# Moving low parts behind the norm's tokens, the accumulator's start ahead of the context product, and the gate keys one step later

## What was changed

Five places, in the order of the diff:

- SyncE leaves out the mid and low k parts of the last expert's unit in the turns without latent attention ahead (q = 2 and 3); ScalarE issues those three DMAs, at (6, 1) and (6, 2).
- TensorE's projection of the gate keys goes from (0, 0) to (0, 1), followed by the value projection of expert 1, and then by the gate scores. ScalarE's copy of the keys goes from (0, 0) to (0, 1), ahead of the copy of these values.
- VectorE starts the accumulator (acc = be2 part + h1) ahead of the context product (norm_ctx) at the first step of the last unit, not behind it.
- In the last turn VectorE does half of the second-last accumulation before the statistics of the last second norm, and half behind them.
- GpSimd makes the low part of q at (e, 2), behind its wait for the normed tokens (zs_done), where the low part of k stands, not at (e, 1) behind the power.

```diff
--- before.py
+++ after.py
@@ -413,6 +413,8 @@
                 for part in range(3):
                     for side, parts, stack, ready, arrived in sides:
                         if side and (q, unit) == (0, 0) or side and part and (q, unit) == (0, 1):
+                            continue
+                        if side and part and unit == E and q + EARLY >= NQ:
                             continue
                         sp.wait_ge(ready[part].sem, ready[part].to(through(q, unit)))
                         sp.nop(nofuse=True)
@@ -777,16 +779,16 @@
                             a_q(n, 4)
                             pe.wait_ge(x1T_done.sem, x1T_done.at(q, e - 1))
                             a_k(n, 5)
-                    if e == 0:
-                        if b == 0:
-                            pe.wait_ge(w_done.sem, w_done.at(q, 0))
-                            project(c_["gate_w"], xT[q % 2], 6, keys_done)
-                        if b == 1:
-                            pe.wait_ge(keys_out.sem, keys_out.at(q, 1))
-                            for i in range(G):
-                                m = pe.matmul(psum[0:T, 6, i * E:(i + 1) * E], seq(keysT, i), c_["gate_q"][:, :],
-                                              start=True, stop=True)
-                            m.then_inc(gscore_done.sem, 1)
+                    if (e, b) == (0, 1):
+                        pe.wait_ge(w_done.sem, w_done.at(q, 0))
+                        project(c_["gate_w"], xT[q % 2], 6, keys_done)
+                        pe.wait_ge(q_top.sem, q_top.to(through(q, 3)))
+                        proj_v(q, 1, 4)
+                        pe.wait_ge(keys_out.sem, keys_out.at(q, 1))
+                        for i in range(G):
+                            m = pe.matmul(psum[0:T, 6, i * E:(i + 1) * E], seq(keysT, i), c_["gate_q"][:, :],
+                                          start=True, stop=True)
+                        m.then_inc(gscore_done.sem, 1)
                     if b == 2 and e == 6:
                         pe.wait_ge(gated_done.sem, gated_done.at(q, 1))
                         pe.wait_ge(v_out.sem, v_out.to(through(q, e + 2)))
@@ -812,7 +814,7 @@
                                          5: (catT_out, 1), 6: (rope_mul, 1)}[e]
                             pe.wait_ge(reader.sem, reader.at(n, k))
                         out_proj(q, e, expert_ctx[(e - 1) % 2], "wo", e - 1, 6)
-                    if b == 1 and e + 1 < E:
+                    if b == 1 and 0 < e < E - 1:
                         if e + 2 < E:
                             pe.wait_ge(q_top.sem, q_top.to(through(q, e + 3)))
                         elif ahead:
@@ -1053,11 +1055,11 @@
                 act.wait_ge(z1T_done.sem, z1T_done.at(n, 1))
                 act.activation(xT[n % 2][:, :], bank(i), ACT.Copy).then_inc(xT_done.sem, 1)
 
-            def stack_k(unit, part):
-
-                ready, par = (k_top, k_mid, k_low)[part], parity(0, unit)
-                act.wait_ge(ready.sem, ready.to(through(0, unit)))
-                act.wait_ge(b_done.sem, b_done.to(steps_before(0, unit)))
+            def stack_k(unit, part, q=0):
+
+                ready, par = (k_top, k_mid, k_low)[part], parity(q, unit)
+                act.wait_ge(ready.sem, ready.to(through(q, unit)))
+                act.wait_ge(b_done.sem, b_done.to(steps_before(q, unit)))
                 for i, pair in enumerate(PAIRS):
                     if pair[1] == part:
                         act.dma_start(k_stack[par][i:STACK:len(PAIRS), 0:H * C],
@@ -1138,11 +1140,14 @@
                         if b == 0:
                             top(*after, 0, 4)
                             top(*after, 1, 5)
-                    if b == 1 and e + 1 < E:
+                    if b == 1 and 0 < e < E - 1:
                         v_evac(q, e + 1, 4)
-                    if (e, b) == (0, 0):
+                    if not ahead and e == 6 and b in (1, 2):
+                        stack_k(E, b, q)
+                    if (e, b) == (0, 1):
                         act.wait_ge(keys_done.sem, keys_done.at(q, 1))
                         act.activation(keysT[:, :], bank(6), ACT.Identity, bias=col["gate_b"]).then_inc(keys_out.sem, 1)
+                        v_evac(q, 1, 4)
                     if (e, b) == (0, 2):
                         act.wait_ge(gd_done.sem, gd_done.at(q, 1))
                         act.activation(g_e[0:T, :], g_d[0:T, :], ACT.Exp, scale=GATE_SCALE).then_inc(ge_done.sem, 1)
@@ -1529,11 +1534,6 @@
                         gate_rank()
                     if (e, b) == (2, 0):
                         gate_shares()
-                    if (e, b) == (7, 0):
-                        dve.wait_ge(be2_done.sem, be2_done.at(q, 1))
-                        dve.wait_ge(out_sent.sem, out_sent.at(q, 0))
-                        dve.tensor_tensor(acc[0:T, :], psum[0:T, 6, :], h1_tok[q % 2][0:T, :],
-                                          ALU.add).then_inc(acc_init.sem, 1)
                     if e and b == 1:
                         residual(e - 1)
                         first_norm(e - 1)
@@ -1549,6 +1549,11 @@
                 for i, (qq, unit, b, step) in enumerate(steps):
                     if 0 < i < len(steps) - 1:
                         row_max(*steps[i + 1])
+                    if (unit, b) == (E, 0):
+                        dve.wait_ge(be2_done.sem, be2_done.at(q, 1))
+                        dve.wait_ge(out_sent.sem, out_sent.at(q, 0))
+                        dve.tensor_tensor(acc[0:T, :], psum[0:T, 6, :], h1_tok[q % 2][0:T, :],
+                                          ALU.add).then_inc(acc_init.sem, 1)
                     if i and b == 0:
                         norm_ctx(*steps[i - 1])
                     if b == 3:
@@ -1589,15 +1594,16 @@
                     dve.wait_ge(rstd2_done.sem, rstd2_done.at(q, e + 1))
                     dve.tensor_tensor(rg[0:T, :], rstd[0:T, :], v3(gated)[:, :, e], ALU.mult).then_inc(rg_done.sem, 1)
 
-                def second_add(e):
+                def second_add(e, of=range(G)):
 
                     dve.wait_ge(rg_done.sem, rg_done.at(q, e + 1))
-                    for b in range(G):
+                    for b in of:
                         ins = dve.scalar_tensor_tensor(tok(acc, b), tok(w_tok, b), rg[0:T, b:b + 1], tok(acc, b),
                                                        ALU.mult, ALU.add)
                         if q == NQ - 1 and e == E - 1 and b == G // 2 - 1:
                             ins.then_inc(half_done, 1)
-                    ins.then_inc(acc_done.sem, 1)
+                    if of[-1] == G - 1:
+                        ins.then_inc(acc_done.sem, 1)
 
                 def second_norm_out(e):
 
@@ -1620,9 +1626,9 @@
                         a_norm2_out(n)
                 if not more_turns:
                     second_scale(E - 2)
-                    dve.wait_ge(rg_done.sem, rg_done.at(q, E - 1))
+                    second_add(E - 2, range(G // 2))
                     second_stats(E - 1)
-                    second_add(E - 2)
+                    second_add(E - 2, range(G // 2, G))
                     second_centre(E - 1)
                 if more_turns:
                     one, two = steps_of((following, 1))[:2]
@@ -1708,11 +1714,10 @@
                         rest(pool, *after, 1)
                     if e > 0 and b == 1:
                         power(q, e, G, veps, rstd, veps_done, rstd_done)
-                    if split and b == 1:
-                        low(pool, *after, 0)
                     if e > 0 and b == 2:
                         pool.wait_ge(zs_done.sem, zs_done.at(q, e))
                     if split and b == 2:
+                        low(pool, *after, 0)
                         low(pool, *after, 1)
                     if e < E and b == 2:
                         if e == 0:
```

## The computation

```python
h = layer_of_conv_relu_batchnorm(x)                      # (128, 121, 128)
h = h + mla(_layernorm(h))                               # 8 heads of 16 (+2 rotary), causal
x = _layernorm(h)
keys = x @ gate_Wk.T + gate_bk                           # the gate
gated = top2(softmax(keys @ expert_queries.T * D**-0.5)) # shares of 8 experts
def expert(x, ...):                                      # for each of 8 experts
    q, k, v = split(x @ Wqkv.T + bqkv)
    ctx = softmax(q @ k.T * 16**-0.5) @ v                # 8 heads, 121 tokens
    x1 = _layernorm(x + ctx @ Wo.T + bo) * g1 + be1      # the first norm
    f = gelu(gelu(x1 @ W1.T + bf1) @ W2.T + bf2)
    return _layernorm(x1 + f) * g2 + be2                 # the second norm
h = h + sum_e gated[..., e] * expert_e(x)
```

## The kernel as it stood

| | before |
|---|---|
| median of 3 runs | 876.11 us (875.88 to 878.85) |
| profiled execution, time | 872.83 us |
| profiled execution, span of the slowest core | 871.0 us |
| TensorE busy (matmul) | 825.1 us, 95% |
| VectorE busy | 574.8 us, 66% |
| ScalarE busy | 516.0 us, 59% |
| GpSimd busy | 302.8 us, 35% |
| granted TensorE clock, mean of the eight cores | 0.989 to 0.994 of full speed |

### One profiled run, no edit

The page is one execution under the profiler, slowest core; times in us unless marked ns, Lnnn a source line. Parts: engine busy times, 40 slices in busy tenths (PEclk is TensorE's granted clock), DMA queues, the critical chain, the costliest instruction groups (busy, mean ns, idle before and its releaser), DMA issues.

```text
span 871.0 us, 25386 instructions; the slowest of 8 cores (867.2 to 871.0 us)
## 1 busy us (share of the span) xinstructions
PE 825.1 (95%) x10054; PEld 592.4 (68%) x10054; DVE 574.8 (66%) x1643; ACT 516.0 (59%) x955; POOL 302.8 (35%) x375
## 2 busy tenths in 40 slices
PE   7998898999999999999999999999999999999995
PEld 3455576888885547888885558788844588887552
DVE  3348535886873678987774587876546877764466
ACT  2433446777745566777755666776655667664542
POOL 0003403555530144555510244553212544531011
PEclk9999999999999999999999999999999999998998
DMA  6894405344320033443500143434001335340000
GB/s 159 194 295 153 113 3 139 105 105 119 96 75 2 12 81 89 110 110 101 132 18 1 29 109 82 120 92 131 10 1 52 86 90 133 91 119 2 0 1 12
DMA packets 71652, 73.38 MB, mean 84 GB/s; under 512 B 9222, under 2 KB 68486, under 8 KB 71278
## 3 DMA queue, kind: packets, MB, share of 16 engines
q1 hardware_dynamic: 68798, 70.12, 30.4%
q10 hardware_dynamic: 1584, 1.25, 0.6%
q0 software_dynamic: 1152, 0.38, 0.2%
HBM read 16.45 MB, written 0.99 MB: 20 GB/s over the span
## 4 chain that ended last, share of the span: by engine, by line
PE 65%; DVE 15%; issue 10%; POOL 4%; ACT 2%; DMA 2%; SPq 1%; ACTq 0%; DVEq 0%; POOLq 0%
PE psum L867 12%; PE psum L924 11%; PE psum L578 8%; PE psum L481 6%; PE psum L606 6%; PE psum L523 5%; DVE neg_max L1278 4%; PE psum L558 4%; PE psum L540 4%; PE psum L587 3%; DVE st L1254 3%; POOL rstd L1649 3%; DVE z_tok L1268 2%; PE psum L601 2%; PE psum L593 1%
## 5 line engine op out<-in xcount | busy, mean ns | idle before, releaser
L966 ACT ACTIVATE probs<-psum 121x484 f32<-121x484 f32 x288 | 150.1, 573 | 140.6 <-PE psum L578 118.8
L1278 DVE TENSOR_REDUCE neg_max<-psum 121x8 bf16<-121x968 f32 x144 | 167.2, 1161 | 49.3 <-PE psum L523 37.0
L1649 POOL TENSOR_TENSOR rstd<-veps,minus_half 121x4 f32<-121x4 f32 x64 | 64.6, 1010 | 253.9 <-DVE veps L1263 253.7
L1183 ACT ACTIVATE h1T<-psum,ecols 128x484 f32<-128x484 f32 x128 | 84.1, 663 | 86.9 <-PE psum L867 82.2
L924 PE MATMUL psum<-h1T,w 128*128 128x484 f32 x256 | 123.6, 569 | 0.0
L867 PE MATMUL psum<-x1T,w 128*128 128x484 f32 x256 | 123.6, 571 | 0.0
L540 PE MATMUL psum<-q_stack,k_stack 96*128 96x121 bf16 (+1 forms) x1152 | 109.8, 217 | 0.0
L558 PE MATMUL psum<-ident_b,neg_max 121*128 121x121 bf16 x1104 | 105.4, 218 | 0.2
L523 PE MATMUL psum<-k_stack,q_stack 96*128 96x121 bf16 (+1 forms) x1152 | 87.1, 218 | 16.8 <-DVE neg_max L1278 10.0
L523 PEld LDWEIGHTS psum<-k_stack,q_stack 96*128 96x128 bf16 (+1 forms) x1152 | 69.6, 98 | 47.1 <-issue 24.1
L578 PE MATMUL psum<-probs,v_one 121*32 121x121 f32 x2304 | 88.7, 271 | 0.0
(11 more groups left out here) (178 smaller groups left out, 1373.1 us busy)
## 6 DMA issues: line engine op xcount, KB each, us to landing
q_stack<-q_part SPq DMA_DIRECT2D x216, 121.0 KB, 2.4
k_stack<-k_part SPq DMA_DIRECT2D x207, 121.0 KB, 2.4
x1T<-in_x SPq DMA_DIRECT2D x15, 468.8 KB, 4.8
w<-in_w SPq DMA_DIRECT2D x2, 2048.0 KB, 15.4
k_stack<-k_part ACTq DMA_DIRECT2D x9, 121.0 KB, 3.9
out<-acc SPq DMA_DIRECT2D x3, 242.0 KB
wo<-in_wo SPq DMA_DIRECT2D x1, 512.0 KB, 5.5
bo_rows<-in_bo_rows SPq DMA_DIRECT2D x1, 512.0 KB, 7.1
```

The lines of the kernel that those rows point to most:

```text
L966: act.activation(probs[b % 2][0:T, half * C:(half + 1) * C], psum[0:T, 2 + half, 0:C], ACT.Exp, scale=MLA_SCALE if unit == 0 else EXP_SCAL ...
L1183: act.activation(h1T[:, c * C:(c + 1) * C], bank(c), ACT.Gelu, bias=ecol(f"bf1_{c}", e)).then_inc(gelu1_done.sem, 1)
L1278: dve.tensor_reduce(neg_max[b % 2][0:T, :].rearrange("p (a h) -> p a h", a=2), psum[0:T, 0:2, 0:C].rearrange("p a (h k) -> p a h k", h=HG) ...
L1649: pool.tensor_tensor(dst[0:T, 0:m], src[0:T, 0:m], minus_half[0:T, 0:m], ALU.pow).then_inc(rstd_sig.sem, 1)
```

## Forecast, written ahead of the run

TensorE was taken to bound the kernel (825.1 us busy of 871.0). Gains of 6.5, 2.4, 2.2, 0.9 and 0.5 us sum to 12.5 us; less 1.5 us returned, this gave 865.1 us, range 860.0 to 869.5.

## On the chip

Run time went up by 0.73%.

| | before | after |
|---|---|---|
| median | 876.06 us (6 runs) | 882.73 us (6 runs) |
| ratio | 1 | 1.0073, 95% interval 1.0048 to 1.0098 |
| spans of the eight cores, profiled | 867.2 to 871.0 us | 874.5 to 878.4 us |
| granted TensorE clock, cores | 0.989 to 0.994 | 0.978 to 0.984 |
| TensorE busy, slowest core | 825.1 us | 829.6 us |

The change made the kernel 0.73% slower, where 1.25% faster was forecast. One run of each kernel (996.28 us of before, 924.49 us of after) was disturbed and is left out of the ratio.

A forecast was written before the change was run, and what follows sets the result against it.

The forecast's parts named there:

- three fewer DMAs in SyncE's row make the stack early enough: At the last unit, whose stack comes late twice (2.6 us): relieving SyncE's row of three DMAs gains 2.2 us.
- GpSimd's low part: In the norms: low part of q behind z_tok ends mutual hindering, closing 6.5 of 10.0 us of row-maxima waits.
- The accumulator: Its start holds up the output projection 2.8 us; moving the addition into VectorE's idle time before the context product gains 2.4 us.
- The gate keys: At turn starts: a step later avoids 1.8 us waiting for the last centring; possible key-copy wait leaves 0.9 us net gain.
- The split end: At the end of the last turn: splitting the addition gains half of a 1 us addition, 0.5 us.
- The way to a slower kernel: Later low part of q delays GpSimd in 26 units: TensorE waits 9.5 us against 5 us gains, 880.6 us; slower: 0.03.

## Looking back

### Why the prediction was wrong

The forecast was 865.1 us (860.0 to 869.5), from five gains; the kernel before had 876.11 us in the first runs and 876.06 us beside the changed kernel, and 882.73 us was measured for the changed kernel. Below, a stretch is the time between the starts of two TensorE instructions, as the median of the eight cores in the profiled executions.

**Main cause.** ScalarE issues the last three k DMAs of the last expert in turns 2 and 3, and the last one stands behind the exponentials of step (6, 2): in turn 2 it was issued at 611.77 us, against 608.65 us from SyncE before, with the gate's transposes, the last work ahead of the scores that need it, at 611.07 and 611.14 us. It landed 2.3 us after its issue, against 2.4 us from SyncE. TensorE reaches those scores and waits 2.52 us, and its granted clock then falls to 0.50 (1.2 GHz in place of 2.4 GHz) until about 624 us. With this part alone added to the kernel before, the time rose from 874.36 to 886.15 us; with it alone taken out of the changed kernel, the time was 870.47 us, 0.42% faster than before.

**The step that failed.** I took "three fewer DMAs in SyncE's row make the stack early enough" and put down 2.2 us of gain. I counted SyncE's queue and never asked where ScalarE's instruction stream stands at (6, 2). The rows to read were there: before, SyncE was done at 609.20 us, and ScalarE's exponentials of that step ran from 610.45 to 611.49 us. In place of 2.2 us gained, the waits grew by 2.7 and 1.7 us (turns 2 and 3).

The gain was misread as well. I took the waits for the stack, 2.6 us in two, as both the last unit's. On that core one of 1.39 us stood at 138.71 us, in turn 0, where this part changes nothing; only the other, 1.25 us at 784.67 us, stood at the last unit, in turn 3, and in turn 2 no core waited. And in turn 3 SyncE's queue was not the only reason: its last k part took 3.2 to 4.2 us from issue to landing there, against 2.3 to 2.4 us in turn 2. Why it did is open.

**The second half of that step.** A wait was priced by its length alone. The stretch behind it, from the last expert's first scores to the feed-forward stage, took 20.3 and 20.4 us. With SyncE issuing the whole stack again and all else as changed, it took 15.8 us in both turns: 4.5 and 4.6 us less, and the two together are twice what the waits themselves added. Core 6 of the kernel before showed it already in turn 3: a wait of 1.25 us, and 19.5 us where the other seven took 16.4 us, though core 0 of them had waited 1.5 us. The Trainium skill, "TensorE: Matmul & The Clock Gate", "HAM oscillation — how this bites in real kernels", tells of a kernel in which waits for DMAs made TensorE fall to the low clock again and again; here the trace agrees, with one fall in each of two turns.

**GpSimd's low part: right in its cause, the size partly by chance.** Forecast were 6.5 us, all of them out of the 10.0 us for which TensorE waited for the row maxima. Alone on the kernel before, the later low part took 6.7 us off the attention stages of the four turns, but the waits for the row maxima fell by only 3.5 us, to 6.5 us, and those for z_tok from 1.5 to 0.7 us; the rest stands in no wait that the trace names. With it the time went from 874.36 to 870.18 us; the longest z_tok instruction fell from 1,133 to 350 ns. The Trainium skill, "SBUF — State Buffer", "SBUF: two separate sides", says that VectorE, in a two-port mode or with two inputs in SBUF, and GpSimd share a port pair under an exclusive lock, which the one that starts first holds for its whole instruction. That one instruction of a norm could stretch to 1.13 us beside GpSimd's of 1.10 us, with the median at 0.34 us, agrees with that; in which mode the z_tok instructions run, no run here shows.

**The accumulator: right.** Forecast were 2.4 us. The 2.8 us of waits for it are gone. The stretch of the last unit went from 16.4 to 15.8 us in turns 2 and 3, and with the accumulator and the split end beside the low part, turns 0 and 1 took 0.6 and 0.5 us less than with the low part alone: 2.3 us over four turns. It was not run alone.

**The gate keys: wrong in sign.** Forecast were 0.9 us of gain. The wait of 0.61 us for the previous turn's last centring was visible, but the projection behind it filled time in which the next row maxima were not ready either. TensorE at the start of turn 2, after:

```profile
525.23 0.60 PE L525 MATMUL psum<-k_stack,q_stack 96*128 96x121 bf16 x8 [1.69 <-DVE neg_max L1283]
...
526.53 1.03 PE L608 MATMUL psum<-xT,gate_w 128*128 128x484 f32 x2
527.40 1.04 PE L621 MATMUL psum<-wv,xT 128*121 128x128 f32 x8
```

Both row maxima and centring end a long row on VectorE. Taking the projection away left a wait of 1.69 us, and the projection is then done on top of it. With SyncE issuing the whole stack and the gate work put back, the stretches of the four turns were 2.7 us shorter than with it moved: the waits for the row maxima were 6.5 us and not 11.2 us, those for the centring 1.8 us where there had been none. In the time this did not show: the ratios to the kernel before were 0.9939 and 0.9958, and their intervals overlap. In turn 1 of the changed kernel four of eight cores were granted a mean clock of 0.91 from 325 to 345 us, and their attention stage took 134.7 us, against 133.3 us on the others, of which core 1 had the same wait of 1.7 us there.

**The split end: right.** From the start of the last "up" matmul to the end of the span it was 14.5 us before (871.0 less 856.5 us) and 14.0 us after (878.4 less 864.4 us). It was not run alone either.

**The way to a slower kernel.** The prediction's strongest one gave 880.6 us, near the 882.73 us that were measured, but by another path: the low part of q delaying GpSimd and the stacks of every unit. With that part alone the kernel took 870.18 us against 874.36 us. That the numbers lie close is chance.

The parts, by stretches: 6.7, 2.3 and 0.5 us gained are 9.5 us; 2.7 us lost at the gate, 4.4 us in waits for the stack and 9.1 us at the low clock are 16.2 us. The difference is 6.7 us slower, and 6.67 us was measured. That it fits so closely is chance: the profiled executions themselves differ by 7.4 us on the slowest core (871.0 and 878.4 us), as turn 1 lost another 0.7 us in the median (the low clock of four cores) and turn 3 some 0.6 us ahead of the wait, and the time is that of the slowest core and not of a median one.

### What to carry to other kernels

Before a DMA is handed to another engine to relieve the first, look in the trace for the moment at which that engine reaches the new place: an issue in an instruction stream waits for all that stands ahead of it, and a queue that looks long may still have been the earlier one. Work that stands between two waits on the same late engine is filling, not delay; when it is moved, the second wait takes its length. And price a new wait of the busiest engine with what the clock does after it, on every core, as the slowest one is the metric.

### What the hardware showed

The low clock came in pieces. In the changed kernel and in the kernel before with ScalarE's issue alone, TensorE took 3.0 to 3.1 us from the gate's transposes to the last unit's first scores (0.4 us without a wait) in all 32 cases: two turns, eight cores, two kernels. Each time the stretch from these scores to the feed-forward stage was longer: 17.4 to 20.5 us against 15.8 us in the first, 18.0 to 21.0 against 16.4 us in the second, that is 1.6, 3.1 or 4.5 to 4.7 us more. With shorter waits it differed from core to core of the same kernel: with SyncE's issue restored, 2.0 us from transposes to scores were followed by 15.8 us on core 5, and 1.7 us on the same core by 17.4 us. A wait of TensorE therefore has a price that varies, and it is the slowest of eight cores that pays it: in that kernel seven cores spanned 860.3 to 865.3 us and one, with 19.0 us behind its wait in turn 2 (and first scores that began 3 to 4 us later than on most), 871.4 us.

The same 121 KB stacking DMA took from 2.2 to 4.3 us from issue to landing, and it went by the moment and not by the issuing engine. The last k part of the last unit landed 2.24 to 2.31 us after ScalarE's issue in the changed kernel, in both turns on all cores, and 2.9 to 4.1 us after ScalarE's issue one step sooner. From SyncE, in the kernel before, it took 2.25 to 2.40 us in turn 2 and 3.16 to 4.22 us in turn 3. A median over a whole kernel hides this: the changed kernel has 3.3 us for ScalarE's queue and 2.4 us for SyncE's, but nine of ScalarE's fifteen DMAs stand at 85 to 136 us and took a median of 3.7 us, and its last part landed in 2.3 us.
